# Second layer's gather stage: the normalisation moves from GpSimd and VectorE to ScalarE, with four accumulators and longer lags

## The chip, the core and the metric
The kernel runs on one core of a Trainium2 chip. The metric is device time in microseconds (us). A core has five engines with instruction streams of their own: TensorE (PE, matrix products; its weight loads are shown as PEld), VectorE (DVE), ScalarE (ACT), GpSimd (POOL) and SyncE (SP, which only issues transfers here). They meet through semaphores.

## The reference
Four graph layers run in a row on 10,000 nodes with 512 features; after each, the result is added to its input and normalised over the features. The stage in question is the second layer's sum over edges and the third layer's sums over segments of nodes:

```python
h = x @ W.T + b
out = jax.ops.segment_sum(norm[:, None] * h[row], col, num_segments=n)
return jax.nn.relu(out)
...
x = _layernorm(x + _L1_gnn_ref(x, edge_index, L1_gnn_W, L1_gnn_b), axis=-1)
x = _layernorm(x + _L2_gnn_ref(x, edge_index_t), axis=-1)
```

`_layernorm` subtracts the mean of a row and divides by the square root of its variance + 1e-5. `_L2_gnn_ref` needs, for each segment of nodes, the sum of the normalised rows.

## The kernel before
Nodes stand in 80 tiles of 128 rows. The state (`X`, read by `state(t)`) stays in SBUF for the whole kernel: 512 f32 values of each row. A stage before this one writes `h`, scaled by `dis1`, to a table in HBM. The stage here (names `n2_...`, L1312 to L1465) does the following for each tile t:

- POOL gathers rows of the table with indirect DMAs: one per tile into `gA` (8 buffers) and one per two tiles into `gB`, whose halves belong to the two tiles. Their indices are copied first (`slotidx`, L1371). Which of the fetches under `pool.If` runs depends on a flag of the input; here it is the `else` branch. SP loads the tile's own rows of the table into `n_y` (L1345, `load`).
- ACT writes the 0/1 square `ohA` in two instructions (L1435 and L1439, `hots`), DVE writes `ohB` (L1397, `hotB`), one per two tiles.
- PE sums the gathered rows: two products into one PSUM accumulator `psA`, of which there are two (L1456 and L1457, `sums`).
- DVE adds the tile's own rows (L1403, `own`), ACT applies relu and scale (L1429, `relu`), DVE adds the state (L1408, `sum_`) and takes mean and variance (L1072, `statistics`; L1078, `aggregate`).
- POOL raises variance + 1e-5 to the power -0.5 in two instructions (L1083, L1086, `power`), and DVE writes the normalised tile into the state (L1104, called from `norm`), after the square `kh` of the tile's segments (L1418).
- PE multiplies `kh` by the state and adds to `psF`, the sums over segments (L1463, `segments`). After the last tile DVE copies `psF` (L1423), and a barrier ends the stage.

All products here are f32; each stands in the trace as two records of about 0.6 us.

The order on each engine is written by hand: `pipe(engine, stages, 80, unroll)` takes stages with lags, and in step t every stage with lag k runs for tile t-k, in the order of the list. The first 16 steps and those after the 80th are straight code, the others a loop with 8 steps in its body. Engines take their instructions strictly in order; a wait at the head of a stream holds all that stands behind it.

Of the kernel before, what the change touches and what calls it, by code (L numbers as in the profile page):

```python
# [49 lines left out]
def build(nc, x, ea, src_cols, dst_cols, runs, dst_steps, path, path_right, path_left,  # L50
          leaf_dst, leaf_src, dst_rows, w1, b1, w2, bn_cols, wt, b, wc, bc, wl, bl, out):
    ctx = ExitStack()
    with ctx:
# [1258 lines left out]
        with ExitStack() as s:  # L1312
            slotidx = sb(s, "n2_idx", [P, G // 2, FIELDS], I32)
# [4 lines left out]
            ln = Norm(s, "n2", Q)  # L1318
            kh = cB[:].rearrange("p (u n) -> p u n", u=4)
            far = cB[:].rearrange("p (u n) -> p u n", u=4)[:, 2:4, :]  # L1320
            psA = [ps(s, f"n2_psA{i}") for i in range(2)]
# [12 lines left out]
            o_in = sem("n2_o_in")  # L1334
            r_in = sem("n2_r_in")
# [3 lines left out]
            with nc.Block() as block:  # L1339
                @block.sync  # L1340
                def _(sp):
                    tp.on_sync(sp)
                    def load(t, u, r):
                        wait(sp, ln.x_in, t + 1 - Q)
                        sp.dma_start(ln.y[:, u % Q, :], table1[rows(t), :]).then_inc(hs_ld[u % Q], 16)  # L1345
                    pipe(sp, [(load, 0)], NT, G)

                @block.gpsimd
                def _(pool):
# [7 lines left out]
                    def fetch(into, table, field, v, signal):  # L1357
                        pool.indirect_dma_start(  # L1358
                            out=into, out_offset=None, in_=table,
                            in_offset=bass.IndirectOffsetOnAxis(ap=slotidx[:, v, field:field + 1], axis=0),  # L1360
                            bounds_check=NP - 1, oob_is_err=False).then_inc(signal, 16)

                    def gather(t, u, r):
                        if u % 2:
                            return
                        h = u // 2
                        k = r * (G // 2) + h
                        wait(pool, gA_ld[u], 16 * r)
                        wait(pool, gA_ld[u + 1], 16 * r)
                        wait(pool, gB_ld[h], 16 * r)  # L1370
                        nc.gpsimd.tensor_copy(slotidx[:, h, :], IDX[:, bass.ds(k, 1), :].rearrange("p a f -> p (a f)")  # L1371
                                              ).then_inc(idx_in, 1)
                        wait(pool, agg_done, t + 2 - G)
                        wait(pool, idx_in, k + 1)
                        pool.nop().then_inc(idx_seen, 1)
                        with pool.If(table_mode > 0):
                            fetch(gA[:, u, :], sums1, EID_A, h, gA_ld[u])
                            fetch(gA[:, u + 1, :], sums1, EID_A + 1, h, gA_ld[u + 1])
                        with pool.Else():
                            fetch(gA[:, u, :], table1, SRC_A, h, gA_ld[u])  # L1380
                            fetch(gA[:, u + 1, :], table1, SRC_A + 1, h, gA_ld[u + 1])
                        fetch(gB[:, h, :], table1, SRC_B, h, gB_ld[h])

                    def power(t, u, r):
                        ln.power(pool, t, u % Q)
# [453 lines left out]
```

## Time and profile before

| | before |
|---|---|
| median of 3 runs | 1926.02 us (1924.03 to 1927.27) |
| the profiled execution | 1926.89 us, its span 1925.1 us |
| PE busy over the span | 1629.1 us (85%) |
| DVE | 1477.7 us (77%) |
| POOL | 1163.9 us (60%) |
| ACT | 771.2 us (40%) |

A page of the profile gives shares of the whole span. The stage here takes 1148.2 to 1457.8 us of it, some 16%, so a share over the span says little; the views to use are those that can be cut to a stretch. In the timeline, a row shows start, duration, engine, line, output and inputs; what stands in brackets is how long the engine sat idle before it and what ended that. "issue" there is time in which nothing that the profile shows was waited for: register work, branches, and the sequencer's own time.

### The profile page before, as it was taken

To read this page: it belongs to the slowest core of one execution; us is meant where nothing else is said; L and a number is where in the kernel's file an instruction comes from. 1 tells how busy PE (TensorE), PEld (TensorE's weight loads), DVE (VectorE), ACT (ScalarE), POOL (GpSimd) and SP (SyncE) were. 2 spreads that over 40 slices of the span, in tenths; PEclk is the share of its full clock that TensorE was granted. 3 is DMA by queue.
4 is the path that set the end of the run, shared out by engine and by line. 5 is a ranking of instruction groups with operands and counts; after the bars stand their busy time and mean duration, and the time that the engine had idled before them with its cause. 6 is when DMAs were issued, how large, how long until landed. Compare 5 with 4: busy or idle time off the path is not lost. (4 is left out here: it accounts for less than half of the span.)

```text
span 1925.1 us, 32194 instructions
## 1 busy us (share of the span) xinstructions
PE 1629.1 (85%) x6701; PEld 1043.2 (54%) x6701; DVE 1477.7 (77%) x3146; ACT 771.2 (40%) x1492; POOL 1163.9 (60%) x1437
## 2 busy tenths in 40 slices
PE   4722799999999999939999978888887999968886
PEld 2311577777777767727877762222224777744443
DVE  8875677877777777469999945778786888847777
ACT  6911344444444444316666653333331333311000
POOL 4606566565656654146555537777763777767775
PEclk9855899999999999959999997999998999979889
DMA  1005344353534443136767634444541111134444
GB/s 40 0 6 154 100 141 151 117 157 110 163 113 147 140 125 110 39 131 215 227 221 217 220 133 126 144 146 144 144 127 50 49 50 49 44 97 141 143 142 139
DMA packets 152319, 236.44 MB, mean 123 GB/s; under 512 B 30371, under 2 KB 61715, under 8 KB 152272
## 3 DMA queue, kind: packets, MB, share of 16 engines
q1 hardware_dynamic: 119568, 169.01, 27.1%
q0 software_dynamic: 32704, 66.92, 13.1%
q8 instruction: 15, 0.25, 0.1%
q14 instruction: 32, 0.26, 0.0%
HBM read 203.24 MB, written 68.20 MB: 141 GB/s over the span
## 5 line engine op out<-in xcount | busy, mean ns | idle before, releaser
L1029 PE MATMUL psU<-w2p,gT 128*128 128x512 f32 x960 | 242.4, 402 | 18.1 <-DVE gT L882 17.9
L1019 PE MATMUL psG<-hT,w1p 128*128 128x512 f32 x960 | 245.1, 405 | 6.0 <-DVE hT L877 6.0
L1302 PE MATMUL n_psU<-wt_parts,n_xT 128*128 128x512 f32 x960 | 235.2, 394 | 0.0
L818 POOL TENSOR_TENSOR S<-S,sq 128x512 f32<-128x512 f32 x80 | 111.5, 1394 | 185.5 <-ACT sq L977 182.2
L1019 PEld LDWEIGHTS psG<-hT,w1p 128*128 128x128 f32 x960 | 177.8, 190 | 66.5 <-issue 26.6
L1029 PEld LDWEIGHTS psU<-w2p,gT 128*128 128x128 f32 x960 | 174.6, 188 | 66.7 <-DVE gT L882 22.8
L1302 PEld LDWEIGHTS n_psU<-wt_parts,n_xT 128*128 128x128 f32 x960 | 181.6, 189 | 38.4
L1072 DVE BATCH_NORM_STATS2 n_st<-n_y 128x6 f32<-128x512 f32 x240 | 165.0, 688 | 2.9
L1456 PE MATMUL n_psA<-n_gA,n_ohA 128*128 128x512 f32 x160 | 93.4, 667 | 47.4 <-ACT n_ohA L1439 26.5
L1182 POOL TENSOR_TENSOR X<-X,aB 128x512 f32 (+1 forms) x80 | 114.4, 1436 | 29.4 <-DMA X<-d_dram 28.9
L1429 ACT ACTIVATE n_y<-n_y,dis 128x512 f32<-128x512 f32 x80 | 57.7, 722 | 180.3 <-DVE n_y L1403 180.3
L872 DVE TENSOR_TENSOR hs<-psA,xs 128x512 f32<-128x512 f32 x80 | 55.0, 687 | 97.5 <-DMA xs<-in_x 67.9
L1358 POOL DMA_INDIRECT n_gA<-table,n_idx x80 | 96.9, 1211 | 54.3 <-issue 45.4
L782 POOL DMA_INDIRECT gA<-in_x,slotidx x80 | 86.6, 1083 | 48.4 <-POOL slotidx L797 35.0
L977 ACT ACTIVATE sq<-ds,real 128x512 f32<-128x512 f32 x80 | 58.0, 725 | 125.5 <-DVE ds L890 125.5
L949 ACT ACTIVATE pA<-mA 128x512 fp32r<-128x512 f32 x80 | 50.4, 630 | 140.8 <-DVE mA L844 140.7
L1751 ACT ACTIVATE n_aT<-n_psA 128x128 f32<-128x128 f32 x80 | 22.2, 277 | 205.6 <-PE n_psA L1770 205.6
L1678 POOL DMA_INDIRECT n_gA<-table,n_idx x80 | 85.3, 1067 | 31.3 <-issue 23.6
L1086 POOL TENSOR_TENSOR n_rs<-n_ve,power_of 128x1 f32<-128x1 f32 x160 | 95.1, 595 | 12.5
L1534 POOL TENSOR_TENSOR X<-n_xn,cl 128x512 f32 (+1 forms) x80 | 102.2, 1278 | 0.4 <-DVE n_xn L1104 0.4
L1775 PE MATMUL n_psO<-wls,n_aT 128*128 128x512 f32 x160 | 100.1, 712 | 0.0
L782 POOL DMA_INDIRECT mA<-in_ea,slotidx x80 | 82.1, 1026 | 24.4 <-issue 24.4
(317 smaller groups left out, 3995.9 us busy)
## 6 DMA issues: line engine op xcount, KB each, us to landing
xs<-in_x SPq DMA_DIRECT2D x80, 256.0 KB, 4.3
d_dram<-ds SPq DMA_DIRECT2D x80, 256.0 KB, 3.6
X<-d_dram SPq DMA_DIRECT2D x80, 256.0 KB, 3.5
n_x<-in_x SPq DMA_DIRECT2D x80, 256.0 KB, 2.9
table<-n_h SPq DMA_DIRECT2D x80, 256.0 KB, 3.1
n_y<-table SPq DMA_DIRECT2D x80, 256.0 KB, 2.7
out_x<-n_xo SPq DMA_DIRECT2D x80, 256.0 KB, 2.0
n_rid<-rid_dram SPq DMA_DIRECT2D x80, 64.0 KB, 2.9
```

The costliest lines, as they stand in the source:

```text
L782: pool.indirect_dma_start(out=into, out_offset=None, in_=table, in_offset=bass.IndirectOffsetOnAxis(ap=slotidx[:, v, field:field + 1], axi ...
L818: nc.gpsimd.tensor_tensor(S2[:], S2[:], sq[:, u, :], ALU.add).then_inc(s2_in, 1)
L1019: last_one = mm(psG[m % 2][:, :], w1p[:, i, c, f], hT[:, j, c, :], start=c + i + j == 0, stop=c + i == DC)
L1029: last_one = mm(psU[u % 2][:, :], gT[:, i, c, f], w2p[:, j, c, :], start=c + i + j == 0, stop=c + i == DC)
L1072: nc.vector.bn_stats(self.st[:, u, :], self.y[:, u, :]).then_inc(self.st_in, 1)
L1086: nc.gpsimd.tensor_tensor(self.rs[:, u:u + 1], self.ve[:, u:u + 1], power_of[:, 1:2], ALU.pow).then_inc(self.rs_in, 1)
L1182: nc.gpsimd.tensor_tensor(state(t), state(t), aB[:], ALU.mult).then_inc(da_in, 1)
L1302: last_one = mm(psU[u % 2][:, :], xT[:, u % 2, i, f], wp[:, j, c, :], start=False, stop=c + i == DC)
L1358: pool.indirect_dma_start(out=into, out_offset=None, in_=table, in_offset=bass.IndirectOffsetOnAxis(ap=slotidx[:, v, field:field + 1], axi ...
L1456: mm(psA[u % 2][:, :], ohA[:, u % Q, :], gA[:, u, :], start=True, stop=False)
L1534: nc.gpsimd.tensor_tensor(state(t), xn[:, u % 2, :], cl[:], ALU.add).then_inc(X_in, 1)
L1775: mm(psO[u % 2][:, :], aT[:, u % 2, :], ws[:], start=True, stop=True).then_inc(O_done, 1)
```

## The change
In the second layer's gather stage:

- POOL no longer computes the power. `indices` copies the indices of four tiles at once, and `gather` runs two steps later.
- The sum of message and state is written into the state itself (`sum_`), statistics are read from there, and the n_y buffer is free once it is done; SP's load waits for that.
- For two tiles at a time ACT takes the square root of variance + 1e-5 (`deviation`), DVE its reciprocal (`invert`) and -mean times it (`offsets`); ACT then writes scale * state + offset over the state (`apply`). DVE's instruction that normalised goes.
- Four accumulators `psA` in place of two; statistics, mean and scale have 8 slots.
- The lags grow: `own` from 2 to 3, `relu` from 2 to 3, `sum_` and statistics from 3 to 4, `segments` from 4 to 10. `segments` waits for `kh_in` too.

```diff
-slotidx = sb(s, "n2_idx", [P, G // 2, FIELDS], I32)
+slotidx = sb(s, "n2_idx", [P, 2, 2, FIELDS], I32)
...
-ln = Norm(s, "n2", Q)
+ys = sb(s, "n2_y", [P, Q, D])
+st = sb(s, "n2_st", [P, G, 6])
+mv = sb(s, "n2_mv", [P, G, 2])
+sd = sb(s, "n2_sd", [P, G])
+rs = sb(s, "n2_rs", [P, G])
+nb = sb(s, "n2_nb", [P, G])
...
-psA = [ps(s, f"n2_psA{i}") for i in range(2)]
+psA = [ps(s, f"n2_psA{i}") for i in range(4)]
...
         def load(t, u, r):
-            wait(sp, ln.x_in, t + 1 - Q)
-            sp.dma_start(ln.y[:, u % Q, :], table1[rows(t), :]).then_inc(hs_ld[u % Q], 16)
+            wait(sp, y_in, t + 1 - Q)
+            sp.dma_start(ys[:, u % Q, :], table1[rows(t), :]).then_inc(hs_ld[u % Q], 16)
...
+        def indices(t, u, r):
+            if u % Q:
+                return
+            for v in range(u, u + Q):
+                wait(pool, gA_ld[v], 16 * r)
+            wait(pool, gB_ld[u // 2], 16 * r)
+            wait(pool, gB_ld[u // 2 + 1], 16 * r)
+            nc.gpsimd.tensor_copy(slotidx[:, u // Q, :, :], IDX[:, bass.ds(r * (G // 2) + u // 2, 2), :]
+                                  ).then_inc(idx_in, 1)
         def gather(t, u, r):
             if u % 2:
                 return
             h = u // 2
-            k = r * (G // 2) + h
-            wait(pool, gA_ld[u], 16 * r)
-            wait(pool, gA_ld[u + 1], 16 * r)
-            wait(pool, gB_ld[h], 16 * r)
-            nc.gpsimd.tensor_copy(slotidx[:, h, :], IDX[:, bass.ds(k, 1), :].rearrange("p a f -> p (a f)")
-                                  ).then_inc(idx_in, 1)
             wait(pool, agg_done, t + 2 - G)
-            wait(pool, idx_in, k + 1)
+            wait(pool, idx_in, r * (G // Q) + u // Q + 1)
             pool.nop().then_inc(idx_seen, 1)
             with pool.If(table_mode > 0):
-                fetch(gA[:, u, :], sums1, EID_A, h, gA_ld[u])
-                fetch(gA[:, u + 1, :], sums1, EID_A + 1, h, gA_ld[u + 1])
+                fetch(gA[:, u, :], sums1, u // Q, h % 2, EID_A, gA_ld[u])
+                fetch(gA[:, u + 1, :], sums1, u // Q, h % 2, EID_A + 1, gA_ld[u + 1])
             with pool.Else():
-                fetch(gA[:, u, :], table1, SRC_A, h, gA_ld[u])
-                fetch(gA[:, u + 1, :], table1, SRC_A + 1, h, gA_ld[u + 1])
-            fetch(gB[:, h, :], table1, SRC_B, h, gB_ld[h])
-
-        def power(t, u, r):
-            ln.power(pool, t, u % Q)
-        pipe(pool, [(gather, 0), (power, 6)], NT, G)
+                fetch(gA[:, u, :], table1, u // Q, h % 2, SRC_A, gA_ld[u])
+                fetch(gA[:, u + 1, :], table1, u // Q, h % 2, SRC_A + 1, gA_ld[u + 1])
+            fetch(gB[:, h, :], table1, u // Q, h % 2, SRC_B, gB_ld[h])
+        pipe(pool, [(indices, 0), (gather, 2)], NT, G)
...
-            V.tensor_tensor(ln.y[:, u % Q, :], psA[u % 2][:, :], ln.y[:, u % Q, :], ALU.add
+            V.tensor_tensor(ys[:, u % Q, :], psA[u % 4][:, :], ys[:, u % Q, :], ALU.add
                             ).then_inc(o_in, 1)
         def sum_(t, u, r):
             dve.wait_ge(r_in, t + 1)
-            V.tensor_tensor(ln.y[:, u % Q, :], ln.y[:, u % Q, :], state(t), ALU.add).then_inc(ln.y_in, 1)
+            V.tensor_tensor(state(t), ys[:, u % Q, :], state(t), ALU.add).then_inc(y_in, 1)
         def statistics(t, u, r):
-            ln.statistics(dve, t, u % Q)
+            dve.wait_ge(y_in, t + 1)
+            dve.nop().then_inc(seen, 1)
+            V.bn_stats(st[:, u, :], state(t)).then_inc(st_in, 1)
         def aggregate(t, u, r):
-            ln.aggregate(dve, t, u % Q)
-
-        def norm(t, u, r):
+            wait(dve, nb_in, t + 1 - G)
+            dve.wait_ge(st_in, t + 1)
+            dve.nop().then_inc(seen, 1)
+            V.bn_aggr(mv[:, u, :], st[:, u, :]).then_inc(mv_in, 1)
+
+        def invert(t, u, r):
+            if u % 2:
+                both = slice(u - 1, u + 1)
+                dve.wait_ge(sd_in, t + 1)
+                wait(dve, x_in, t + 1 - G)
+                V.reciprocal(rs[:, both], sd[:, both]).then_inc(rs_in, 2)
+
+        def offsets(t, u, r):
+            if u % 2:
+                both = slice(u - 1, u + 1)
+                dve.wait_ge(rs_in, t + 1)
+                V.scalar_tensor_tensor(out=nb[:, both], in0=mv[:, both, 0], scalar=-1.0, in1=rs[:, both],
+                                       op0=ALU.mult, op1=ALU.mult).then_inc(nb_in, 2)
+
+        def key_hots(t, u, r):
             wait(dve, F_done, t - 1)
             V.tensor_scalar(kh[:, u % 2, 0:NT], keys[:], skey[:, bass.ds(t, 1)], None,
                             ALU.is_equal).then_inc(kh_in, 1)
-            ln.apply(dve, t, u % Q, state(t))
-        pipe(dve, [(sum_, 3), (own, 2), (statistics, 3), (hotB, 0), (aggregate, 3), (norm, 4)], NT, G)
+        pipe(dve, [(hotB, 0), (own, 3), (invert, 8), (sum_, 4), (offsets, 8), (key_hots, 9),
+                   (statistics, 4), (aggregate, 4)], NT, G)
...
-            nc.scalar.activation(ln.y[:, u % Q, :], ln.y[:, u % Q, :], ACT.Relu,
+            nc.scalar.activation(ys[:, u % Q, :], ys[:, u % Q, :], ACT.Relu,
                                  scale=dis1[:, bass.ds(t, 1)]).then_inc(r_in, 1)
+
+        def deviation(t, u, r):
+            if u % 2:
+                both = slice(u - 1, u + 1)
+                wait(act, rs_in, t + 1 - G)
+                act.wait_ge(mv_in, t + 1)
+                nc.scalar.activation(sd[:, both], mv[:, both, 1], ACT.Sqrt, bias=power_of[:, 0:1]
+                                     ).then_inc(sd_in, 2)
+
+        def apply(t, u, r):
+            act.wait_ge(nb_in, t + 1 if u % 2 else t + 2)
+            act.nop().then_inc(seen_act, 1)
+            nc.scalar.activation(state(t), state(t), ACT.Identity, scale=rs[:, u:u + 1],
+                                 bias=nb[:, u:u + 1]).then_inc(x_in, 1)
...
-        pipe(act, [(relu, 2), (hots, 0)], NT, G)
+        pipe(act, [(hots, 0), (relu, 3), (deviation, 6), (apply, 9)], NT, G)
...
-            wait(pe, o_in, t - 1)
-            mm(psA[u % 2][:, :], ohA[:, u % Q, :], gA[:, u, :], start=True, stop=False)
-            mm(psA[u % 2][:, :], ohB[half_, h % 2, :], gB[half_, h, :], start=False,
+            wait(pe, o_in, t + 1 - 4)
+            mm(psA[u % 4][:, :], ohA[:, u % Q, :], gA[:, u, :], start=True, stop=False)
+            mm(psA[u % 4][:, :], ohB[half_, h % 2, :], gB[half_, h, :], start=False,
                stop=True).then_inc(agg_done, 1)
         def segments(t, u, r):
-            pe.wait_ge(ln.x_in, t + 1)
+            pe.wait_ge(x_in, t + 1)
+            pe.wait_ge(kh_in, t + 1)
             first_one, last_one = isinstance(t, int) and t == 0, isinstance(t, int) and t == NT - 1
             mm(psF[0:NT, :], kh[:, u % 2, 0:NT], state(t), start=first_one, stop=last_one
                ).then_inc(F_done, 1)
-        pipe(pe, [(sums, 0), (segments, 4)], NT, G)
+        pipe(pe, [(sums, 0), (segments, 10)], NT, G)
```

How the streams change, row by row. On DVE, in the loop's body, for one tile before (`n_psA` is the accumulator, `cB` holds `kh`, L1104 writes the normalised tile):

```order
L1403 TENSOR_TENSOR n_y<-n_psA,n_y 128x512
L1072 BN_STATS n_st<-n_y 128x6
L1078 BN_AGGR n_mv<-n_st 128x2
L1418 ISA
L1418 TENSOR_SCALAR cB<-keys,skey 128x80
L1104 TENSOR_SCALAR X<-n_y,n_mv,n_rs 128x512
L1408 ISA
L1408 TENSOR_TENSOR n_y<-n_y,X 128x512
```

and now, at an odd tile, which has the two small instructions of the pair (an even tile has neither):

```order
L1418 TENSOR_TENSOR n_y<-n_psA,n_y 128x512
L522 REGISTER_ALU
L1441 RECIPROCAL n_rs<-n_sd 128x2
L1423 ISA
L1423 TENSOR_TENSOR X<-n_y,X 128x512
L1447 SCALAR_TENSOR_TENSOR n_nb<-n_mv,n_rs 128x2
L1452 ISA
L1452 TENSOR_SCALAR cB<-keys,skey 128x80
L1428 BN_STATS n_st<-X 128x6
L1434 BN_AGGR n_mv<-n_st 128x2
```

L1104 is gone from the stream, and with it the place where DVE stood behind POOL. On POOL, in the loop's body, for two tiles before (`sums` is the fetch of the branch that isn't taken):

```order
L1371 COPY n_idx<-IDX 128x6
L522 REGISTER_ALU
L1376 COMPARE_AND_BRANCH
L1358 DMA n_gA<-sums,n_idx 128x512 x2
L1376 UNCONDITIONAL_BRANCH
L1358 DMA n_gA<-table,n_idx 128x512 x2
L1379 UNCONDITIONAL_BRANCH
L1358 DMA n_gB<-table,n_idx 128x512
L1082 REGISTER_ALU
L1083 TENSOR_TENSOR n_ve<-n_mv,power_of 128x1
L1086 TENSOR_TENSOR n_rs<-n_ve,power_of 128x1
```

and now, for the second pair of a group of four, whose indices are there already:

```order
L522 REGISTER_ALU x2
L1394 COMPARE_AND_BRANCH
L1372 DMA n_gA<-sums,n_idx 128x512 x2
L1394 UNCONDITIONAL_BRANCH
L1372 DMA n_gA<-table,n_idx 128x512 x2
L1397 UNCONDITIONAL_BRANCH
L1372 DMA n_gB<-table,n_idx 128x512
```

Nothing but the branch and the three transfers is left, with one copy of 128x12 for each four tiles. On ACT, where a tile had three instructions, now (`n_sd` once for two tiles):

```order
L1483 ISA
L1483 ACTIVATE cB<-iota,dlA 128x128
L1486 REGISTER_ALU
L1487 ACTIVATE n_ohA<-cB,ones 128x128
L1463 REGISTER_ALU
L1463 ACTIVATE n_y<-n_y,dis 128x512
L522 REGISTER_ALU
L1471 ACTIVATE n_sd<-n_mv,power_of 128x2
L1477 ISA
L1477 ACTIVATE X<-X,n_nb,n_rs 128x512
```

The squares for tile t come first in a step, the relu of tile t-3 behind them, and the whole stage holds no table load, before or now.

## Rows read from the trace of the kernel before

**Rows 1.** Busy time by stretch: stretch, its length, busy us (instructions) of each engine.
```profile
core 0: us, PE busy (x) PEld busy (x) DVE busy (x) ACT busy (x) POOL busy (x), PEclk, DMA share, GB/s
1160.00:1182.00 22.00, 20.84 (x21) 5.34 (x22) 9.95 (x22) 5.66 (x12) 15.61 (x19) 0.50 0.40 112
1197.97:1446.27 248.30, 218.44 (x416) 56.14 (x414) 198.67 (x450) 97.64 (x207) 181.28 (x271) 1.00 0.48 141
```

**Rows 2.** Waits from 1198 to 1446 us: total us, times, longest.
```profile
DVE X L1104 <- POOL n_rs L1086: 43.6, 33, 1.8
PE n_psA L1456 <- ACT n_ohA L1439: 26.5, 33, 1.2
POOL n_ve L1083 <- DVE n_mv L1078: 5.6, 3, 1.9
```

**Rows 3.** Timeline of POOL, one pair of tiles: start us, us, engine, line.
```profile
1300.58 1.08 POOL L1358 DMA_INDIRECT n_gA<-table,n_idx  x1 [1.04 <-issue]
1301.96 1.39 POOL L1358 DMA_INDIRECT n_gA<-table,n_idx  x1 [0.30 <-DVE X L1104]
...
1304.68 0.20 POOL L1083 TENSOR_TENSOR n_ve<-n_mv,power_of 128x1 f32<-128x1 f32 x1
...
1306.27 0.61 POOL L1371 COPY n_idx<-IDX 128x6 int32 x1
1307.92 1.08 POOL L1358 DMA_INDIRECT n_gA<-table,n_idx  x1 [1.04 <-issue]
```

**Rows 4.** Timeline of PE: first product, ready tiles, last tiles, stage's end.
```profile
1161.16 2.05 PE L1456 MATMUL n_psA<-n_gA,n_ohA 128*128 128x512 f32 x2 [17.55 <-DMA n_gB<-table,n_idx]
...
1181.17 1.99 PE L1463 MATMUL n_psF<-X,cB 128*80 128x512 f32 x2
...
1197.97 1.02 PE L1456 MATMUL n_psA<-n_gA,n_ohA 128*128 128x512 f32 x2
...
1200.90 1.02 PE L1456 MATMUL n_psA<-n_gA,n_ohA 128*128 128x512 f32 x2
...
1443.27 1.10 PE L1456 MATMUL n_psA<-n_gA,n_ohA 128*128 128x512 f32 x2
...
1446.27 1.02 PE L1456 MATMUL n_psA<-n_gA,n_ohA 128*128 128x512 f32 x2
...
1457.10 0.69 DVE L1423 COPY aB<-n_psF 80x512 f32<-80x512 f32 x1 [2.40 <-PE n_psF L1463]
```

**Rows 5.** Timeline of DVE, one tile.
```profile
1299.40 0.69 DVE L1403 TENSOR_TENSOR n_y<-n_psA,n_y 128x512 f32<-128x512 f32 x1
...
1300.00 0.69 DVE L1072 BATCH_NORM_STATS2 n_st<-n_y 128x6 f32<-128x512 f32 x1
...
1300.83 0.18 DVE L1078 BATCH_NORM_AGGREGATE n_mv<-n_st 128x2 f32<-128x6 f32 x1
...
1300.96 0.26 DVE L1418 TENSOR_SCALAR cB<-keys,skey 128x80 f32<-128x80 f32 x1
1301.14 0.74 DVE L1104 TENSOR_SCALAR X<-n_y,n_mv,n_rs 128x512 f32 x1
...
1301.80 0.67 DVE L1408 TENSOR_TENSOR n_y<-n_y,X 128x512 f32<-128x512 f32 x1
...
1302.40 0.68 DVE L1403 TENSOR_TENSOR n_y<-n_psA,n_y 128x512 f32<-128x512 f32 x1
```

**Rows 6.** Groups of DVE from 1197.97 to 1446.27 us: B's selection squares.
```profile
L1397 DVE TENSOR_SCALAR n_ohB<-iota,dlB 128x128 f32<-128x128 f32 x34 | 10.5, 309 | 0.0
```

**Rows 7.** Line L1408, durations ns min/median/max.
```profile
L1408 DVE TENSOR_TENSOR n_y<-n_y,X x80: 659/680/693, 1166.7 to 1451.1; 128x512 f32<-128x512 f32 x80
```

**Rows 8.** Lines L1239 and L328, durations ns min/median/max.
```profile
L1239 DVE SCALAR_TENSOR_TENSOR n_nb<-n_mv,n_rs x40: 146/1244/1286, 853.5 to 1128.8; 128x2 f32<-128x2 f32 x40
L328 DVE RECIPROCAL dis<-deg x1: 653/653/653, 106.3 to 106.3; 128x80 f32<-128x80 f32 x1
```

**Rows 9.** Groups of ACT, whole span: the first normalisation's apply.
```profile
L1260 ACT ACTIVATE n_xn<-X,n_nb,n_rs 128x512 f32 (+1 forms) x80 | 65.1, 814 | 52.5 <-DVE n_nb L1239 52.5
```

More of the change, by code:

```diff
@@ L1334, in build @@
             o_in = sem("n2_o_in")
+            y_in = sem("n2_y_in")
+            st_in = sem("n2_st_in")
+            mv_in = sem("n2_mv_in")
+            sd_in = sem("n2_sd_in")
+            rs_in = sem("n2_rs_in")
+            nb_in = sem("n2_nb_in")
+            x_in = sem("n2_x_in")
+            seen = sem("n2_seen")
+            seen_act = sem("n2_seen_act")
             r_in = sem("n2_r_in")
@@ L1355, in _, with fetch @@
                     table_mode = pool.value_load(mode_i[0:1, 0:1], min_val=0, max_val=1)
-                    def fetch(into, table, field, v, signal):
+                    def fetch(into, table, c, k, field, signal):
                         pool.indirect_dma_start(
                             out=into, out_offset=None, in_=table,
-                            in_offset=bass.IndirectOffsetOnAxis(ap=slotidx[:, v, field:field + 1], axis=0),
+                            in_offset=bass.IndirectOffsetOnAxis(ap=slotidx[:, c, k, field:field + 1], axis=0),
                             bounds_check=NP - 1, oob_is_err=False).then_inc(signal, 16)
+                    def indices(t, u, r):
[7 more added lines that the diff above has]
+                                              ).then_inc(idx_in, 1)
                     def gather(t, u, r):
```

## The prediction
> **What bounds the stage now.** I read the views from the outside in. A look at the stretches comes first: from the first product of tile 10 to that of tile 79 the stage runs evenly, 248.3 us for 69 tiles, so 3.60 us a tile [rows 1, 4]. PE is busy 218.4 us of it at a granted clock of 1.00 (the level of 2.4 GHz), 88%, so no engine's busy share says outright that it is the bound.
>
> The waits come next. PE stands 26.5 us, in 33 waits, for ScalarE's square ohA; VectorE stands 43.6 us for POOL's power; and POOL itself has waited for another engine for only 5.6 us, in 3 waits [rows 2]. An engine that all others wait for and that waits for none is the one to look at. Its timeline, one pair of tiles [rows 3]: from the first gather of one pair to that of the next 7.34 us pass (1307.92 - 1300.58), 3.67 a tile, and each gap in it is "issue" or as short as one: 1.04 before the first gather, 0.30 before the second. What is put down to L1104 there is as long as the plain gap, so it isn't a wait to be had back. POOL's own stream of three gathers, four power instructions and a copy is the bound, by way of VectorE (L1104 stands in front of the next tile's sum), then ScalarE (relu stands in front of the squares), then PE.
>
> What PE can do when all is ready shows in two places: 1197.97 to 1200.90, in straight code, is 2.93 us from one tile to the next, and 1443.27 to 1446.27, in the loop, is 3.00 [rows 4]. So the reader is to see a stage that runs at 3.6 with a floor of PE at 2.93 to 3.0.
>
> **The change, engine by engine, as time per tile.**
>
> POOL. The power goes: from 1304.68 to 1306.27, 1.59 us a pair. The copy, 0.61 us in that row, comes half as often. 7.34 - 1.59 - 0.31 = 5.44 a pair, 2.72 a tile [rows 3]. That is under PE's floor, so POOL stops being the bound. The gathers run up to 7 tiles ahead of PE, and the wait for agg_done, which alone is left, is met then.
> The second gather of the pair takes 1.39 us where the first takes 1.08; it starts 0.16 us after VectorE's sum, L1408, which has two SBUF inputs and is not lengthened itself [rows 3, 5, 7]. The sum stays, so I keep the 1.39. The Trainium skill (SBUF — State Buffer, "Who interferes with whom") has it that a VectorE instruction with two SBUF inputs contends with a GpSimd instruction that reads SBUF. The rows agree, with the price on GpSimd's side. The rule speaks against this change: offsets is one more such instruction, and if it too meets a gather in each pair, POOL stands at 5.44 + 0.31 = 5.75 a pair, 2.88 a tile. That is just under PE's floor; the sum is the same, but rival 4 comes nearer.
>
> VectorE. From start to start [rows 5]: own 0.60, statistics 0.83, aggregate 0.13, key square 0.18, normalising 0.66, sum 0.60: 3.00. Without L1104 2.34. The square ohB is 0.31 for two tiles, 0.15 a tile [rows 6]. New are two instructions on 128x2 for two tiles. For the scalar_tensor_tensor the same form stands in the layer before: 0.146 at its shortest, 1.244 in the median [rows 8]. For the reciprocal there is 0.653 on 80 columns; two columns should lie near the 0.18 of the aggregate, which also writes 128x2 [rows 5, 8]. Bounds for the pair: 0.15 + 0.15 = 0.3 and 0.65 + 1.24 = 1.9, so 0.15 to 0.95 a tile. I take the low end: the long ones stand next to POOL's products over 128x512, and this stage has none; L1408, which like them has two SBUF inputs, takes 659 to 693 ns in all 80 cases beside POOL's gathers [rows 7]. So 2.34 + 0.15 + 0.15 = 2.65, at most 3.44.
>
> ScalarE. 97.64 us busy in the 69 tiles, 1.42 a tile [rows 1]. It gets one instruction of the form of L1260, 0.81 [rows 9], and a root on 128x2 for two tiles, for which no row has the size; between 0 and L1260's 0.81 it adds 0 to 0.41. 2.2 to 2.6, I take 2.4. The order shows no table load here.
>
> PE. The same six records. One more wait (kh_in), for a square that is written a tile earlier. 2.93 to 3.00; I take 3.0, as the loop's row is the nearer one.
>
> So PE becomes the bound, if nobody's lateness reaches it. I followed one turn, counting from the end E of PE's step t-1. VectorE's key square for tile t-9 waits for the segments product that ends there; behind it stand statistics, aggregate, hotB and own(t-2), ended at about E + 2.2. ScalarE's relu ends at E + 2.9, its apply needs offsets (E + 3.1) and ends at E + 3.9, the squares of tile t+2 at E + 4.7. PE wants them at E + 2 x 2.93 = E + 5.9. Slack 1.2 us. The square ohB has 1.4. An accumulator is asked for again three tiles after its last sum, where it was one before. SP's load gets three steps between its release by sum_ and own, 8.2 us.
>
> **The sum**, against the profiled execution (1926.89 us, span 1925.1):
> - Middle: 69 tiles x (3.60 - 3.0) = 248.3 - 207.0 = -41.3.
> - Fill: PE starts at 1161.16 and works without a break at 0.50 of the clock (1.2 GHz) for five tiles, to 1181.17 [rows 1, 4]. No segments product comes until tile 10, where six came before: tile 5 then ends near 1184, and tiles 6 to 9 take 2 x 1.05 each, so tile 10 starts near 1192.3 in place of 1197.97: -5.7. Gathers at 5.4 a pair are in time for that.
> - Drain: before 10.8 us (1446.27 to 1457.10) [rows 4]. Now ten products over segments come behind the last sums. After them (2.1 us) VectorE still has the own sum of tile 79, two sums, three statistics, three pairs of small instructions and eight key squares, some 7 us, which start some 2 us later behind a key square's wait; then two applies and the last product, 2.6; with wake-ups 13.3. 15.4 in all: +4.6.
> Net -42.4: 1884.5 for the profiled execution. That one is 0.9 above the median of the runs shown, so the forecast for the median is 1926.02 - 42.4 = 1883.6.
>
> The gather's start isn't moved: the memsets stand before it as they did. The next stage begins with PE cold as now.
>
> **Rivals.**
> 1. VectorE takes PE's place at 3.2 us a tile: the small instructions cost 1.1 a pair more than I take. For it: L1239's median. Against it: rows 7. 0.2 x 69 = 13.8 more: 1897.
> 2. ScalarE's queue reaches PE after all: the squares stand behind an apply that waits for offsets, and one of two tiles keeps a wait of 0.78 us, as now (26.5 / 33 = 0.80) [rows 2]. Half of 0.78 a tile is 0.39: 27 more, 1911. Against it stand the 1.2 us of slack.
> 3. Slower: both small instructions cost 1.24, as L1239 in the median, for two tiles 2.5. VectorE is then at 2.34 + 0.15 + 1.24 = 3.73 a tile, all 69 tiles 50 more: 1934. It decides from 3.61 a tile on (42.4 / 69 over 3.0), 2.2 for the two. Against it: the 659 to 693 ns of L1408 beside gathers, and the minimum of 0.146.
> 4. The change doesn't do what it says: POOL stays the bound, as its gaps of 1.04 grow with the branch at every gather and the copy's waits on six transfers. At 3.3 a tile 0.3 x 69 = 21 more: 1904. Against it: 7.34 is already counted with those gaps.
>
> **Chances.** Forecast 0.74, with a range of its own of 1876 to 1892 (PE at 2.93 throughout and a drain of 13 at the low end, 3.1 a tile at the high one). Rival 1 0.09, rival 2 0.06, rival 4 0.05, rival 3 0.04, and 0.02 for something that leaves the time as it was. The range of 8 in 10 is 1876 to 1898: it takes in rival 1 and leaves out the rest. A measurement of this kernel tells 0.2% from no change, some 4 us. Faster by more than that: 0.94, within it 0.02, slower 0.04.
>
> **What the profile after would show.** PE's first product of one tile to that of the next 2.9 to 3.0, with no wait for ohA left in the middle (against 26.5 us). POOL waiting for agg_done, that is for PE, where it waited for nobody. Gathers at 1.0 to 1.1, and 1.4 where one starts beside sum_ or offsets. The small VectorE instructions at 0.15 to 0.2. VectorE idle before the key square, put down to PE's segments product. ScalarE idle under 25% of a tile. A drain of 13 to 16 us from the first product of tile 79 to the copy of psF. Wrong would be: small instructions over 0.7 us, PE waiting for ohA or ohB at each pair, POOL without waits, or a clock below 1.00 in the middle.

## The result

The changed kernel takes 1894.05 us in the median of four runs (1892.18 to 1898.48), beside 1925.03 for the kernel before: 31.0 us less, a ratio of 0.9842 with an interval of 0.9821 to 0.9862. Forecast were 1883.6 us and a gain of 42.4. The time lies inside the range of 8 in 10 (1876 to 1898) and outside the likeliest case's own range (1876 to 1892). The direction held, a quarter of the gain did not come.

The page of the changed kernel's profiled execution (1898.48 us; busy us, share of the span, instructions):

```profile
span 1896.7 us, 32580 instructions
...
PE 1627.7 (86%) x6701; PEld 1054.3 (56%) x6701; DVE 1439.1 (76%) x3146; ACT 835.7 (44%) x1612; POOL 1073.1 (57%) x1257
```

POOL has shed 91 us of work, DVE 39, and ACT has taken on 64. PE has the same 6701 records as before.

Busy time by stretch of the stage, columns as in [rows 1]:

```profile
1160.00:1182.00 22.00, 19.33 (x20) 5.00 (x20) 7.58 (x15) 5.66 (x12) 15.74 (x18) 0.50 0.50 138
1182.00:1195.00 13.00, 13.00 (x14) 3.30 (x14) 7.10 (x17) 5.34 (x12) 5.25 (x6) 0.50 0.52 152
1195.00:1240.00 45.00, 45.00 (x72) 12.65 (x71) 27.36 (x72) 24.33 (x49) 20.30 (x23) 0.78 0.46 132
1240.00:1400.00 160.00, 160.00 (x329) 48.74 (x329) 136.12 (x357) 121.28 (x247) 82.54 (x92) 1.00 0.57 175
```

From 1240 us on PE is busy 160.00 of 160.00 us at a granted clock of 1.00: the bound, as forecast. But ahead of it, from the first product at 1162.67 us to past the end of the second row, PE is as fully busy and the clock is 0.50. The kernel before had 1.00 on the whole way from tile 10 on [rows 1].

The waits between 1200 and 1390 us (total us, times, longest):

```profile
POOL n_gA L1372 <- issue: 81.6, 62, 5.8
ACT n_y L1463 <- DVE n_y L1418: 53.5, 61, 8.8
...
DVE cB L1452 <- PE n_psF L1512: 25.4, 54, 8.5
...
PEld n_psA L1504 <- ACT n_ohA L1487: 2.1, 2, 1.5
```

VectorE waits for PE at its key square. POOL waits too, where it waited for next to nothing [rows 2], though the view calls it "issue". That it is more shows in the gap before a pair's first gather, here the one at 1302.74 us:

```profile
1302.74 1.00 POOL L1372 DMA_INDIRECT n_gA<-table,n_idx  x1 [2.16 <-issue]
```

The gap was 1.04 before [rows 3] and is 1.98 to 2.26 from 1296 to 1315 us, and a pair starts every 5.8 us, two of PE's tiles. The wait of the code that follows PE is the one for agg_done, for room in the buffers; the view itself doesn't name it. ScalarE's square ohA holds up two weight loads in the whole stretch and no product.

The stage in parts, each from starts of rows on PE and of the copy of psF (L1423 before, L1457 after). "Again" is a second profiled execution of the changed kernel:

| us | before | forecast | after | again |
|---|---|---|---|---|
| tile 0 to tile 10 | 36.8 | 31.1 | 40.0 | 40.0 |
| tile 10 to tile 79 | 248.3 | 207.0 | 208.1 | 205.6 |
| of these, tile 10 to 13 | 9.8 | 9.0 | 14.9 | 12.5 |
| tile 79 to the copy of psF | 10.8 | 15.4 | 19.0 | 16.7 |
| the stage | 295.9 | 253.5 | 267.1 | 262.4 |

The first product itself starts at 1162.67 and 1165.39 us, where it did at 1161.16 before [rows 4]. Two executions of one and the same kernel further down (mask and mask2) have it at 1173.0 and 1156.8, so a shift of that size need not be the change's.

### The profile page after: what moved, and what is told of

It reads as the page before. It is cut to its first block and busy times, and to the rows that moved or that the text cites. A ratio compares the mean times of both kernels' runs of the same rounds, so it can differ in the third digit from the quotient of the medians.

```text
span 1896.7 us, 32580 instructions
## 1 busy us (share of the span) xinstructions
PE 1627.7 (86%) x6701; PEld 1054.3 (56%) x6701; DVE 1439.1 (76%) x3146; ACT 835.7 (44%) x1612; POOL 1073.1 (57%) x1257
## 5 line engine op out<-in xcount | busy, mean ns | idle before, releaser
L1029 PE MATMUL psU<-w2p,gT 128*128 128x512 f32 x960 | 244.5, 405 | 22.2 <-DVE gT L882 22.0
L1372 POOL DMA_INDIRECT n_gA<-table,n_idx x80 | 81.8, 1022 | 99.2 <-issue 98.7
L1800 ACT ACTIVATE n_aT<-n_psA 128x128 f32<-128x128 f32 x80 | 22.2, 277 | 205.5 <-PE n_psA L1819 200.7
L1072 DVE BATCH_NORM_STATS2 n_st<-n_y 128x6 f32<-128x512 f32 x160 | 110.5, 691 | 2.9
L1727 POOL DMA_INDIRECT n_gA<-table,n_idx x80 | 84.6, 1057 | 30.5 <-issue 29.2
L1505 PE MATMUL n_psA<-n_gB,n_ohB 64*128 64x512 f32 x160 | 101.2, 716 | 0.0
L1629 ACT ACTIVATE n_xT<-n_psT 128x512 f32<-128x512 f32 x80 | 47.8, 597 | 115.5 <-PE n_psT L1654 115.5
```

The source lines that it names most:

```text
L1029: last_one = mm(psU[u % 2][:, :], gT[:, i, c, f], w2p[:, j, c, :], start=c + i + j == 0, stop=c + i == DC)
L1072: nc.vector.bn_stats(self.st[:, u, :], self.y[:, u, :]).then_inc(self.st_in, 1)
L1505: mm(psA[u % 4][:, :], ohB[half_, h % 2, :], gB[half_, h, :], start=False, stop=True).then_inc(agg_done, 1)
L1727: pool.indirect_dma_start(out=into, out_offset=None, in_=table, in_offset=bass.IndirectOffsetOnAxis(ap=slotidx[:, v, field:field + 1], axi ...
```

## Where the missing gain is: the timeline of the fill

PE in the changed kernel (start us, us, engine, line; each row is one f32 product, two records; "..." stands for rows left out):

```profile
1162.67 2.05 PE L1504 MATMUL n_psA<-n_gA,n_ohA 128*128 128x512 f32 x2 [17.64 <-DMA n_gB<-table,n_idx]
...
1204.72 2.07 PE L1505 MATMUL n_psA<-n_gB,n_ohB 64*128 64x512 f32 x2
1206.72 2.00 PE L1512 MATMUL n_psF<-X,cB 128*80 128x512 f32 x2
...
1212.35 1.99 PE L1512 MATMUL n_psF<-X,cB 128*80 128x512 f32 x2
1214.14 1.55 PE L1504 MATMUL n_psA<-n_gA,n_ohA 128*128 128x512 f32 x2
...
1217.60 1.02 PE L1504 MATMUL n_psA<-n_gA,n_ohA 128*128 128x512 f32 x2
```

Tile 0 starts at 1162.67; each product takes 2.0 us until 1214 and, from the second after that on, 1.0 to 1.1 us. PE is never idle in between. In the kernel before the same products took 2.0 us until the first segments product at 1181.17 [rows 4], and the clock was 1.00 from 1184 on. Here the first segments product comes at 1206.72, 25 us later, because its lag is 10 in place of 4, and the clock rises some 7 us behind it (some 3 us in the second execution, and 2 in the kernel before). My sum let it rise at the old moment on the clock on the wall, "near 1184".

## Experiments on the clock

Theory A: what PE runs in the fill (a product over 128 rows and one over 64, in turn, until the segments product joins) is what keeps the granted clock at 0.50. Theory B: the moment is chance.

**again.** No edit.

> The changed kernel once more, unedited. Open is why its granted clock rose to 1.00 only near 1214 us, 51 us after the stage's first product, where the kernel before rose 22 us after it. Theory A (what PE runs in the fill sets it: until the first segments product, at tile 10, PE alternates a product over 128 rows and one over 64): the rise comes again near tile 12, the time is 1892 to 1898 us. Theory B (chance of the run): the rise moves about by tens of us from run to run, and in a look of this kernel it is likely to come earlier, near tile 5.

Measured: 1895.31 us (1892.12 to 1897.57), ratio to before 0.9816 (0.9797 to 0.9835). Tile 0 to tile 10 takes 40.04 us in both executions, and the 2.0 us products end at tile 12 in the one and at tile 11 in the other. Two later runs with the same fill, power and two, take 40.03 us. It is no chance of one run; B is weak.

**full.** The second product over all 128 rows, for every tile (so the sums also take rows of the other half that do not belong to them).

```diff
-mm(psA[u % 4][:, :], ohB[half_, h % 2, :], gB[half_, h, :], start=False,
+mm(psA[u % 4][:, :], ohB[:, h % 2, :], gB[:, h, :], start=False,
```

> The second of the two products per tile takes all 128 rows of gB and ohB in place of its half (this leaves the sums wrong; the instruction count, the lengths of 512 columns and all waits stay). Theory A (the product over 64 rows is what holds the clock down): the granted clock rises within some 10 us of the first product, tile 10 starts 10 to 20 us earlier than in the changed kernel, and the time is 10 to 20 us below it. Theory B (chance): no systematic difference, rise and time as in the unedited kernel within its scatter of 6 us.

Measured: 1856.39 us (1853.43 to 1857.29), ratio 0.9614 (0.9597 to 0.9631): 39 us below the unedited kernel's repeat (1895.31), where theory A said 10 to 20. PE at the start, and in the even stretch:

```profile
1164.90 2.04 PE L1504 MATMUL n_psA<-n_gA,n_ohA 128*128 128x512 f32 x2 [17.48 <-DMA n_gB<-table,n_idx]
1166.74 1.91 PE L1505 MATMUL n_psA<-n_gB,n_ohB 128*128 128x512 f32 x2
1168.44 1.41 PE L1504 MATMUL n_psA<-n_gA,n_ohA 128*128 128x512 f32 x2
1169.69 1.02 PE L1505 MATMUL n_psA<-n_gB,n_ohB 128*128 128x512 f32 x2
1170.55 1.02 PE L1504 MATMUL n_psA<-n_gA,n_ohA 128*128 128x512 f32 x2
...
1301.36 1.02 PE L1504 MATMUL n_psA<-n_gA,n_ohA 128*128 128x512 f32 x2
1302.21 1.02 PE L1505 MATMUL n_psA<-n_gB,n_ohB 128*128 128x512 f32 x2
1303.07 1.02 PE L1512 MATMUL n_psF<-X,cB 128*80 x2
```

The third product is already short, and from the fourth on each takes its full-clock length: the rise comes 4 us after the first product, not 51. Tile 10 starts 22.4 us after tile 0. The direction is A's; the size holds something A did not name. In the last three rows starts lie 0.86 us apart, 2.57 for a tile's three products, where the changed kernel at full clock has 0.93 to 1.05 and 2.93. Over tiles 10 to 79 the pace is 2.65 a tile, as PE now stands still at times.

**full10.** The same for tiles 0 to 9 alone (so these ten sums take rows that do not belong to them).

```diff
+whole = isinstance(t, int) and t < 10
+rows_of = slice(0, P) if whole else half_
-mm(psA[u % 4][:, :], ohB[half_, h % 2, :], gB[half_, h, :], start=False,
+mm(psA[u % 4][:, :], ohB[rows_of, h % 2, :], gB[rows_of, h, :], start=False,
```

> The changed kernel with the second product over all 128 rows for tiles 0 to 9 alone (these ten tiles' sums are wrong), over its half from tile 10 on. It parts the clock in the fill from the price of the half-height product. If the whole gain of the run with full height everywhere (39 us) is two things, this one has the fill's share only: tile 10 starts 22 to 24 us after tile 0, where the changed kernel takes 40; from there 2.93 us a tile at a granted clock of 1.00; 17 to 24 us off the changed kernel, 1870 to 1878 us. If the clock alone made up the gain (the step of 2.61 being a matter of the clock too), the time is as there, 1853 to 1860; if the clock falls again once half-height products come, tile 10 to 13 take 4 us or more each and the gain is under 10 us.

Measured: 1873.05 us (1867.49 to 1876.03), ratio 0.9711 (0.9675 to 0.9747), 22 below the unedited kernel. Tile 0 to 10: 21.8 us; tile 10 to 79: 202.0, which is 2.93 a tile; the drain 16.7. By the stage in the profiled executions, 262.4 us in "again", 240.6 here, 223.4 in full. So the 39 us are two things: some 22 for the clock in the fill and at tiles 10 to 13, and some 17 for what the 64-row product costs at full clock. Once the clock is up and the segments products run, half-height products do not bring it down: full10 has them from tile 10 on.

**fill.** One more product of full height per tile in the first ten steps, into a bank nobody reads.

```diff
...
+if isinstance(t, int) and t < 10:
+    mm(psW[:, :], ohA[:, u % Q, :], gA[:, u, :], start=True, stop=True)
 mm(psA[u % 4][:, :], ohA[:, u % Q, :], gA[:, u, :], start=True, stop=False)
```

> In the first ten steps PE runs one more product over 128 rows, the selection square ohA on the gathered rows, into a PSUM bank nobody reads; output unchanged. Theory A (PE's mix in the fill): the clock rises within some 10 to 20 us of the first product, as it did in the kernel before once the segments product had joined; the ten extra products cost 2.0 us each before the rise and 1.05 after, and the rise saves 1.0 us on each of the some 20 products up to tile 12, so the time is 5 to 15 us below the changed kernel. Theory B (chance): the ten products cost 10 to 20 us and nothing comes back: 1902 to 1912 us.

Measured: 1882.57 us (1880.98 to 1886.17), ratio 0.975 (0.9734 to 0.9766), 12.7 below the unedited kernel, inside A's 5 to 15 and against B's loss.

```profile
1167.16 2.04 PE L1506 MATMUL n_psW<-n_gA,n_ohA 128*128 128x512 f32 x2 [17.48 <-DMA n_gB<-table,n_idx]
1169.00 1.91 PE L1507 MATMUL n_psA<-n_gA,n_ohA 128*128 128x512 f32 x2
1170.84 1.67 PE L1508 MATMUL n_psA<-n_gB,n_ohB 64*128 64x512 f32 x2
1172.44 1.12 PE L1506 MATMUL n_psW<-n_gA,n_ohA 128*128 128x512 f32 x2
1173.40 1.02 PE L1507 MATMUL n_psA<-n_gA,n_ohA 128*128 128x512 f32 x2
```

Ten added products make the stage shorter. The rise comes 5 us after the first product, with half-height products still in the mix, and tile 10 starts 32 us after the first product instead of 40. This is the cleanest answer to B: nothing else than PE's own work changed, and the output stayed.

**warm.** Eight products of full height while the buffers are cleared and the first gathers run.

```diff
...
+for _ in range(8):
+    mm(psW[:, :], ident[:], state(NT - 1), start=True, stop=True)
 pipe(pe, [(sums, 0), (segments, 10)], NT, G)
```

> Before the stage's first sum, while POOL clears the buffers and the first gathers are under way, PE runs eight products over 128 rows (identity on the last tile of the state) into a PSUM bank nobody reads; output unchanged. Theory A: the clock rises during these eight and is 1.00 at the first sum; if it holds through the fill, tiles 0 to 9 go at the gathers' pace of 2.4 to 2.7 us each and tile 10 starts near 1188 and not 1203, with 20 to 25 us off the time (near 1870). If the fill's own mix also lets the clock fall again, the gain is 0 to 8 us. Theory B (chance): as the unedited kernel, at most 2 us later.

Measured: 1894.67 us (1894.05 to 1896.43), ratio 0.9814 (0.9798 to 0.9831): no gain. PE first, then two stretches by the columns of [rows 1] (PEclk is the third from the right):

```profile
1153.25 9.77 PE L1516 MATMUL n_psW<-X,ident 128*128 128x512 f32 x16 [4.88 <-issue]
1166.19 2.04 PE L1505 MATMUL n_psA<-n_gA,n_ohA 128*128 128x512 f32 x2 [3.18 <-DMA n_gB<-table,n_idx]
1168.17 2.07 PE L1506 MATMUL n_psA<-n_gB,n_ohB 64*128 64x512 f32 x2
```

```profile
1162.00:1166.00 4.00, 1.02 (x3) 0.19 (x1) 0.00 (x0) 0.00 (x0) 3.22 (x5) 0.93 0.45 123
1166.00:1170.00 4.00, 3.81 (x4) 1.00 (x4) 0.00 (x0) 0.00 (x0) 3.08 (x4) 0.50 0.51 136
```

The clock did rise in the eight products (16 records in 9.77 us). Then PE stood 3.18 us for its first gather, and by 1166 the clock was back at 0.50, where the fill left it for 40 us as in the unedited kernel. So warming up ahead of a gap bought nothing. The run doesn't part A from B, since B says the same. Whether the fill alone would have brought the clock down without that gap isn't shown.

**b_full.** The kernel before with the edit of full.

> The kernel before, with the second product of each tile over all 128 rows (the sums are wrong; nothing else differs). PE needs some 0.3 us less per tile. Theory P (POOL is the bound before): the even stretch stays at 3.60 us a tile, and only the start gains, where PE ran 22 us at the lower clock: 5 to 12 us off the time. Rival Q (PE is the bound or shares it): the even stretch falls to 3.3 to 3.4, 20 to 30 us off the time.

Measured: 1933.00 us (1928.20 to 1935.14), ratio to before 1.0008 (0.9993 to 1.0023). From tile 10 to tile 79 it takes 249.7 us, 3.62 a tile, against 248.3 before: making PE's work shorter moves nothing. PE only waits longer for ScalarE's square ohA, 52.9 us in this stretch for 26.5 [rows 2]. So Q falls, and P's pace holds. P's gain in the time, 5 to 12 us, does not: at the start only 2.1 us came (tile 0 to 10 in 34.7 for 36.8), as PE stands there too, 2.23 us for L1104 at the first segments product and 1.66 us for the next ohA, and then runs three products of 1.2 to 1.9 us. In the total even that does not show.

## Experiments on POOL and the accumulators

**power.** Two small instructions per tile back into POOL's stream, read by nobody.

```diff
...
-pipe(pool, [(indices, 0), (gather, 2)], NT, G)
+def idle_power(t, u, r):
+    nc.gpsimd.tensor_tensor(spare[:, 0:1], ones[:, 0:1], power_of[:, 0:1], ALU.add
+                            ).then_inc(spare_in, 1)
+    pool.wait_ge(spare_in, 2 * t + 1)
+    nc.gpsimd.tensor_tensor(spare[:, 1:2], spare[:, 0:1], power_of[:, 1:2], ALU.pow
+                            ).then_inc(spare_in, 1)
+    pool.wait_ge(spare_in, 2 * t + 2)
+pipe(pool, [(indices, 0), (gather, 2), (idle_power, 8)], NT, G)
```

> The changed kernel, with two small GpSimd instructions per tile put back into POOL's stream behind the gathers, of the sizes that the power had (an addition and a power on 128x1, each waited for), on a column nobody reads; nobody waits for them but POOL. Theory P (POOL's own stream was the bound before, whoever reads its results): a pair costs POOL 4.7 us now and 1.6 more with these, 6.3, or 3.15 a tile, above PE's 2.93; the even stretch goes at 3.1 to 3.3 us a tile and the time is 10 to 24 us above the changed kernel. Theory V (it was VectorE's wait for the power's result that cost): nobody waits for these, so tiles stay at 2.93 and the time within 3 us of the changed kernel.

Measured: 1927.86 us (1924.28 to 1933.70), ratio to before 0.9978 (0.9959 to 0.9996): 33 us above the changed kernel, and the whole gain is gone. Theory V falls: nobody reads what these instructions write. The mechanism is P's, its price was too low by 9 us or more. Tile 10 to 79 took 237.9 us, 3.45 a tile, for 3.1 to 3.3, and not evenly: 2.93 a tile from 13 to 33, and 3.62 from 33 to 79, which is the pace of the kernel before. POOL's own timeline says why. Over the 32 pairs from 1186.05 to 1419.25 us a pair takes it 7.29 us in the mean, 3.64 a tile; in the kernel before 32 pairs from 1199.40 on take 7.26. PE waits for no gather from tile 1 to 33, then in 17 places: it used up the gathers that it had in store and went on at POOL's pace.

P had 6.3 us a pair. Of the 0.99 us more, some 0.6 is idle time between POOL's instructions (2.25 us a pair, where P's 4.7 leave 1.64 beside three gathers: 1.20 before a pair's first gather, and up to 0.83 before the copy), the rest the copy, 1.75 for the four small instructions where 1.6 was taken, and gathers of 3.17 us for three where 3.06 is the shortest. A pair with two of the long gathers, with VectorE's sum (L1433):

```profile
1318.19 0.68 DVE L1433 TENSOR_TENSOR X<-n_y,X 128x512 f32 x1
...
1318.48 1.35 POOL L1374 DMA_INDIRECT n_gA<-table,n_idx  x1 [1.08 <-PE n_psA L1515]
...
1320.14 1.00 POOL L1374 DMA_INDIRECT n_gA<-table,n_idx  x1 [0.30 <-issue]
...
1321.29 0.67 DVE L1433 TENSOR_TENSOR X<-n_y,X 128x512 f32 x1
...
1321.45 1.38 POOL L1374 DMA_INDIRECT n_gB<-table,n_idx  x1 [0.30 <-issue]
...
1325.80 1.06 POOL L1374 DMA_INDIRECT n_gA<-table,n_idx  x1 [1.21 <-issue]
```

Two of its gathers take 1.35 and 1.38, and both start 0.16 to 0.29 us after a sum. The one at 1320.14 doesn't, and takes 1.00. PE's timeline shows what a late gather can do to the clock:

```profile
1307.08 1.09 PE L1522 MATMUL n_psF<-X,cB 128*80 x2
1310.04 2.07 PE L1514 MATMUL n_psA<-n_gA,n_ohA 128*128 128x512 f32 x2 [1.87 <-DMA n_gB<-table,n_idx]
1312.04 2.07 PE L1515 MATMUL n_psA<-n_gB,n_ohB 64*128 64x512 f32 x2
...
1315.82 1.38 PE L1514 MATMUL n_psA<-n_gA,n_ohA 128*128 128x512 f32 x2
```

PE stands 1.87 us for a gather, the three products after it take 2.0 us each and the fourth 1.38: a tile of 5.8 us, and such tiles stand at three places of the loop. In the pace this need not be a price of its own, since POOL's pairs were as long before the first of these places (7.35 us in the mean to 1296) as over the whole stretch.

**two.** Two accumulators in place of four, all lags kept.

```diff
...
-psA = [ps(s, f"n2_psA{i}") for i in range(4)]
+psA = [ps(s, f"n2_psA{i}") for i in range(2)]
...
-wait(pe, o_in, t + 1 - 4)
+wait(pe, o_in, t + 1 - 2)
...
```

> The changed kernel with two accumulators in place of four, all lags kept. Theory N (four are needed at these lags): PE's sums of tile t then wait for own of tile t-2, which VectorE reaches some 2.2 us after the end of PE's step t-1, behind its key square, statistics and aggregate; a tile costs 2.93 + 2.2 = 5.1 us, and the time is some 150 us above the changed kernel. Theory M (two would do, VectorE runs ahead of PE): within 3 us of the changed kernel.

Measured: 2267.16 us (2263.14 to 2267.81), ratio 1.1743 (1.1700 to 1.1786), 372 above the changed kernel's repeat and not 150. The wait that releases PE, and the stretch that it is from (1240 to 1600 us):

```profile
PE n_psA L1504 <- DVE n_y L1418: 100.4, 43, 2.8
```

```profile
1240.00:1600.00 360.00, 258.56 (x260) 57.60 (x258) 108.06 (x281) 95.24 (x193) 66.76 (x75) 0.50 0.22 62
```

The wait is what the walk through one turn gave: 100.4 us in 43 cases, 2.33 each, for 2.2. What it had not is the clock, 0.50 throughout, so the three products take some 5.9 us and not 2.93 (258.56 us busy in 44 tiles): with the wait 8.2 a tile, and 8.17 were measured. The four accumulators are no ornament at these lags. That fewer than four but more than two would do wasn't tried.

## A version faster than both

**mask, mask2.** If the half-height product costs PE time and clock, give it full height with a square whose other half is zero. VectorE writes ohB per tile, from a column in which the other half's index is -1.

```diff
...
 def hotB(t, u, r):
-    if u % 2 == 0:
-        wait(dve, agg_done, t + 2 - Q)
-        V.tensor_scalar(ohB[:, u // 2 % 2, :], iota[:], dlB[:, bass.ds(r * (G // 2) + u // 2, 1)],
-                        None, ALU.is_equal).then_inc(ohB_in, 1)
+    wait(dve, agg_done, t + 1 - Q)
+    V.tensor_scalar(ohB[:, u % Q, :], iota[:], dlB2[:, u % 2, bass.ds(r * (G // 2) + u // 2, 1)],
+                    None, ALU.is_equal).then_inc(ohB_in, 1)
...
-mm(psA[u % 4][:, :], ohB[half_, h % 2, :], gB[half_, h, :], start=False,
+mm(psA[u % 4][:, :], ohB[:, u % Q, :], gB[:, h, :], start=False,
```

> The second product of each tile over all 128 rows, with a square per tile whose other half is zero, so that the output is the reference's: VectorE writes ohB for each tile from a column in which the other half's index is -1, one instruction of 0.28 us more for two tiles. Theory H (the 64-row product cost PE 0.36 us a tile and held its clock down in the fill): the granted clock rises within some 8 us of the first product, the even stretch goes at 2.65 to 2.80 us a tile (2.61 plus VectorE's share of the new instruction), 1858 to 1868 us. Rival D (VectorE, now with some 2.8 us of work a tile, gives most back): 2.93 or more a tile in the even stretch, and 1875 to 1885 us from the fill alone.

> The kernel with the masked squares once more, unedited, to tighten its time: 1852 to 1860 us in the median, the even stretch at 2.72 us a tile; it is the fastest so far whose output is the reference's, and should stand 35 to 42 us below the changed kernel.

Measured: 1856.64 us in the first four runs (1850.85 to 1867.82), ratio to before 0.9606 (0.9566 to 0.9645); 1856.81 in six more (1852.69 to 1865.64), ratio 0.9634 (0.9601 to 0.9667): 38 us below the changed kernel and 71 below the one before by the ratio. The even stretch goes at 2.72 us a tile, tile 10 starts 22.2 and 22.5 us after tile 0. The fourth product of the fill already takes 1.02 and 1.09 us, so rows that are multiplied by zero serve the clock as well. Products in the even stretch, 0.86 apart:

```profile
1301.14 1.02 PE L1518 MATMUL n_psA<-n_gA,n_ohA 128*128 128x512 f32 x2
1302.00 1.02 PE L1519 MATMUL n_psA<-n_gB,n_ohB 128*128 128x512 f32 x2
1302.86 1.02 PE L1526 MATMUL n_psF<-X,cB 128*80 x2
```

Rival D falls. The time came out below the 1858 of the first expectation: the new instruction costs less than its length. full, which lacks it, goes at 2.65 a tile, so it costs some 0.07 a tile, where its length of 0.28 for two tiles is 0.14. PE is no longer the only bound in either: it is busy 137.10 of 140 us in full (1240 to 1380 us) and 117.95 of 120 in mask2 (1240 to 1360).

## Why the prediction missed where it did, by its steps

- **What bounds the stage: held.** b_full (PE relieved, nothing gained) and power (POOL loaded with work that nobody reads, and PE back at 3.62 us a tile) show it from both sides. The view that told it was the waits: the engine that waited for 5.6 us in 248 was the one to look at [rows 2, 3].
- **The middle: held, a little better in the pace.** 2.927 us a tile from tile 13 to 79, at 66 of 66 steps; I took 3.0 and had 2.93 as the floor. Taking the loop's one row, 3.00, was wrong: its first product has 1.10 us where one in an unbroken row has 1.02 [rows 4], so PE was not at its floor there. The gain of 4.8 us went again in tiles 10 to 13 at the lower clock (14.9 us for 9.0).
- **The fill: this is the step that failed.** "Tile 5 then ends near 1184, and tiles 6 to 9 take 2 x 1.05 each" let the clock rise when it had risen before. That moment hung on work which the change itself moved: the segments product, from tile 4's step to tile 10's. 40.0 us in place of 31.1, 8.9 of the 13.6 us that the stage of the profiled run took too long. In the medians the miss is 10.4. It is no wait and no busy time that was mis-sized but a level taken over unasked. full10 and fill show it by undoing it: 22 and 13 us. That the segments products end the low clock is seen in five executions (before, after, again, warm, power): it rises 2 to 8 us behind the first of them, whether that comes at 20 us or at 44 us after the first product. In two, where PE stands 2 us in each tile from there on, it does not rise.
- **The drain: low.** 15.4 us were forecast, 16.7 came at a clock of 1.00. In the profiled run it was 19.0: PE works in pieces there, and in that execution the clock fell where in the other it stayed, though PE stood the same 1.79 and 1.15 us in both. PE's timeline of the changed kernel, then the stretch 1420 to 1424 us by the columns of [rows 1], of it and of "again":

```profile
1412.76 2.85 PE L1512 MATMUL n_psF<-X,cB 128*80 x6
1417.40 1.08 PE L1512 MATMUL n_psF<-X,cB 128*80 128x512 f32 x2 [1.79 <-ACT X L1477]
1419.63 1.67 PE L1512 MATMUL n_psF<-X,cB 128*80 128x512 f32 x2 [1.15 <-ACT X L1477]
1421.93 7.79 PE L1512 MATMUL n_psF<-X,cB 128*80 128x512 f32 x12 [0.63 <-DVE cB L1452]
```

```profile
1420.00:1424.00 4.00, 3.37 (x5) 0.85 (x4) 2.03 (x9) 2.94 (x5) 0.00 (x0) 0.50 0.01 4
```

```profile
1420.00:1424.00 4.00, 2.79 (x6) 0.81 (x7) 2.55 (x11) 2.70 (x6) 0.00 (x0) 1.00 0.01 4
```

- **The small instructions and their neighbours** (1200 to 1390 us; count, busy us, mean ns):

```profile
L1372 POOL DMA_INDIRECT n_gA<-table,n_idx x62 | 62.5, 1009 | 81.6 <-issue 81.6
...
L1477 ACT ACTIVATE X<-X,n_nb,n_rs (+1 forms) x61 | 49.0, 803 | 0.0
...
L1447 DVE SCALAR_TENSOR_TENSOR n_nb<-n_mv,n_rs 128x2 f32<-128x2 f32 x31 | 4.8, 154 | 0.0
L1441 DVE RECIPROCAL n_rs<-n_sd 128x2 f32<-128x2 f32 x30 | 4.6, 155 | 0.0
```

  The reciprocal takes 0.155 us and the offsets 0.154, where I took 0.15 each, with bounds at 0.65 and 1.24. ScalarE's apply takes 0.803 for 0.81, and the slack of one turn was there: PE's products waited for no square. Rivals 1 and 3 fall with that, rival 2 with the waits above, rival 4 with PE at 160.00 of 160.00.
- **The gathers: 1.39 was too much.** I kept the long second gather because the sum stays. Its mean is now 1.009 us: among 80 gathers between 1240 and 1400 us none starts less than 0.43 us after a sum of 0.67 us began, and the longest takes 1.12. In power, where the rhythm drifts, the ones that start sooner are long again: 1.53 and 1.50 us at 0.11 and 0.14 behind the sum's start, 1.35 to 1.38 at 0.16 to 0.29, 1.14 to 1.24 at 0.31 to 0.42, and one that starts with the sum itself takes 1.00. The Trainium skill (SBUF — State Buffer, "Who interferes with whom") says that a VectorE instruction with two SBUF inputs contends with a GpSimd instruction that reads SBUF; both traces agree, and what decides is the phase. It changed nothing in the sum, since POOL had room either way.
- **"Or a clock below 1.00 in the middle"** stood among the things that would be wrong. It is what was found at the middle's start. The list was right to name it and the sum should have priced it.
- **What the number owes to luck.** In the profiled stage the steps are off by +8.9 us (fill), +5.9 (tiles 10 to 13), +3.6 (drain) and -4.8 (pace), together 13.6. Without the error in the pace, which went the other way, the time would lie some 5 us further off. It came out near rival 1's 1897, and not by rival 1's mechanism.

The Trainium skill (TensorE: Matmul & The Clock Gate, "Part 1: The HAM clock gate") describes a clock that is released by a busy PE. Here PE was busy 100% of 44 us, from tile 0 to the first segments product, at 0.50; with full-height products alone it had risen after four us. The measurement decides: in this kernel a busy PE was not enough, and which products it was busy with mattered.

## What to carry to other kernels

Before a lag is lengthened, ask what TensorE will run in the fill in its place: the moment at which the clock rose belonged here to the old order of work, and a stretch that is fully busy at half the clock looks healthy in every busy share but not in the column of the granted clock. To find the bound of a balanced pipeline look for the engine that waits for nobody, and prove it with work that nobody reads. A product over half the rows was no cheaper one here; over all rows, with half of the square zero, it was the faster.

## What the runs showed of the hardware that was not expected

- A fully busy PE stayed at a granted clock of 0.50 for 44 us while it alternated 128-row and 64-row f32 products, in all five executions with that fill (after, again, warm, power, two). With 128-row products alone it rose after 4 to 5 us, also where half of the rows were multiplied by zero; with two of 128 rows to one of 64 after 5 us. Why is not settled; the runs show only which work went ahead of the rise.
- f32 products of 512 columns start 0.86 us apart at full clock where all have 128 rows, and 0.93 to 1.06 apart where each third has 64: 2.57 against 2.93 us for three.
- A wait of 1.87 us for a gather was followed by three products at half the clock and part of a fourth; waits of 0.8 us, 33 of them in the kernel before, never were [rows 1, 2]. In between it is open: waits of 1.79 and 1.15 us in the drain kept the clock in one execution and lost it in the other.
- An indirect gather that starts within some 0.4 us after a VectorE sum of two SBUF tensors takes up to 1.53 us instead of 1.00, the longer the closer it follows; one that started with the sum took 1.00.
